# A graph block on eight cores: the softmax's exp moved behind the transposes, its sums to TensorE, new orders, and zeros multiplied in TensorE's gaps

### Which function is being tuned?

```python
h = maximum(layernorm(x), 0)
h = relu(adj @ (h @ Wg0 + bg0)); h = relu(adj @ (h @ Wg1 + bg1))
for p in 1..4:                       # windows of p steps, hidden size 128
    h[:, p-1::p] = lstm_last(Wih[p-1], Whh[p-1], bih[p-1], bhh[p-1], windows(h, p))
x = x + h
h = maximum(layernorm(x), 0)
q, k, v = split(h @ W)               # 4 heads of 32
scores = q @ k.T / sqrt(32) + where(adj == 0, -inf, 0)
x = x + softmax(scores) @ v
```

### What does the change do?

The exp is taken apart. GpSimd subtracts each row's extreme from the masked, negated scores (NS), TensorE transposes the differences, and ScalarE takes the exp of a whole head from PSUM on its way to SBUF. The sums over the keys are products with a matrix of ones on TensorE (DN), which land already transposed and repeated over a head's 32 rows; VectorE takes their reciprocal (RC) from PSUM. The row sums, their transposes (RB), the copies (PC, RD) and the widened reciprocal are gone. All orders are new; the attention's maxima (MX) now all follow the last layer norm. Products of zeros (bf16, 512 columns) are added: two more at the start, two after the first `rstd`, and seven before five stages of the attention.

```diff
-WARM_UP = 10
+WARM_UP, WARM_UP_LATE = 12, 2
...
 ORDER["tensor"], from the last LSTM steps on, after the change:
+        ("h", 1, 9, 1), ("T2", 1, 0), ("V", 0, 0), ("x", 1, 10, 0), ("T1", 0, 1), ("Q", 0, 0), ("h", 1, 10, 0),
+        ("x", 1, 10, 1), ("h", 1, 10, 1), ("T2", 0, 1), ("V", 1, 0), ("K", 0, 0), ("K", 0, 1), ("T1", 1, 1),
+        ("Q", 0, 1), ("K", 1, 0), ("Q", 1, 0), ("S", 0, 0), ("T2", 1, 1), ("Q", 1, 1), ("S", 0, 1), ("K", 1, 1),
+        ("PT", 0, 2), ("S", 1, 0), ("PT", 0, 5), ("PT", 0, 1), ("PT", 0, 4), ("V", 0, 1), ("PT", 0, 0), ("PT", 0, 7),
+        ("PT", 0, 6), ("S", 1, 1), ("PT", 0, 3), ("PT", 1, 1), ("PT", 1, 2), ("PT", 1, 3), ("PT", 1, 0), ("PT", 1, 4),
+        ("DN", 0, 1), ("PT", 1, 5), ("PT", 1, 6), ("DN", 1, 0), ("PT", 1, 7), ("AV", 0, 1), ("DN", 1, 1),
+        ("DN", 0, 0), ("V", 1, 1), ("AV", 0, 0), ("AV", 1, 0), ("AV", 1, 1),
 ORDER["scalar"], its end:
+        ("KC", 1, 0), ("QC", 1, 0), ("HN", 1, 1), ("QC", 1, 1), ("KC", 1, 1), ("EX", 0, 2), ("EX", 0, 5),
+        ("EX", 0, 1), ("EX", 0, 4), ("VC", 0, 1), ("EX", 0, 0), ("EX", 0, 7), ("EX", 0, 6), ("EX", 0, 3),
+        ("EX", 1, 1), ("EX", 1, 2), ("EX", 1, 3), ("EX", 1, 0), ("EX", 1, 4), ("EX", 1, 5), ("EX", 1, 6),
+        ("EX", 1, 7), ("VC", 1, 1),
 ORDER["vector"], its end:
+        ("BN", 0, 1), ("u", 1, 10), ("NM", 0, 1), ("c", 1, 10), ("X2", 1, 2), ("hh", 1, 10), ("X2", 1, 3),
+        ("BN", 1, 1), ("NM", 1, 1), ("MX", 0, 1), ("MX", 0, 0), ("MX", 0, 3), ("MX", 0, 2), ("MX", 0, 5),
+        ("MX", 0, 4), ("MX", 0, 6), ("MX", 0, 7), ("MX", 1, 0), ("MX", 1, 1), ("MX", 1, 2), ("MX", 1, 3),
+        ("MX", 1, 4), ("MX", 1, 5), ("MX", 1, 6), ("MX", 1, 7), ("RC", 0, 1), ("RC", 1, 0), ("OUT", 0, 1),
+        ("RC", 1, 1), ("RC", 0, 0), ("OUT", 0, 0), ("OUT", 1, 0), ("OUT", 1, 1),
 ORDER["gpsimd"]:
+        ("PW1", 0, 0), ("PW1", 0, 1), ("PW1", 1, 0), ("PW1", 1, 1), ("W", 0), ("W", 1), ("W", 2), ("PW2", 0, 0),
+        ("PW2", 1, 0), ("PW2", 0, 1), ("PW2", 1, 1), ("NS", 0, 1), ("NS", 0, 0), ("NS", 0, 2), ("NS", 0, 5),
+        ("NS", 0, 4), ("NS", 0, 6), ("NS", 0, 7), ("NS", 1, 0), ("NS", 1, 1), ("NS", 0, 3), ("NS", 1, 2),
+        ("NS", 1, 3), ("NS", 1, 4), ("NS", 1, 5), ("NS", 1, 6), ("NS", 1, 7),
...
+KEEP_WARM = {("T2", 0, 1): 2, ("T2", 1, 1): 1, ("Q", 1, 1): 2, ("K", 1, 1): 1, ("PT", 0, 2): 1}
...
+                elif name == "NS":
+
+                    s, n = stage[1:]
+                    b, head = unit(n)
+                    pool.wait_ge(*was_read(("S", s, n)))
+                    for qt in range(HALF_T):
+                        last = nc.gpsimd.tensor_scalar(probs[:, s, n, qt, :], probs[:, s, n, qt, :], neg_max[:, s, b, qt, head:head + 1], None,
+                                                       ALU.subtract)
+                    last.then_inc(logit_ready[s], 1)
...
+            pe.wait_ge(rstd1_ready[0], 1)
+            for _ in range(WARM_UP_LATE):
+                mm(gate_ps[1][:, 1, :], warm[:, 0:P], warm[:], start=True, stop=True)
             pe.wait_ge(ident_ready, 1)
             for stage in ORDER["tensor"]:
                 name, s = stage[:2]
+                for _ in range(KEEP_WARM.get(stage, 0)):
+                    mm(claim(stage), warm[:, 0:P], warm[:], start=True, stop=True)
...
                 elif name == "PT":
 
-                    pe.wait_ge(probs_ready[s], ordinal("scalar", ("EX", s, stage[2])))
+                    pe.wait_ge(logit_ready[s], ordinal("gpsimd", ("NS", s, stage[2])))
...
                     for n in range(HEADS):
                         pe.wait_ge(*was_read(("PT", s, HEADS * b + n)))
+                    if name == "DN":
+                        pe.wait_ge(ones_ready, 1)
                     for kt in range(HALF_T):
-                        pe.wait_ge(*was_read(("V", s, kt)))
+                        if name == "AV":
+                            pe.wait_ge(*was_read(("V", s, kt)))
                         for head in range(HEADS):
                             rows = slice(head * HD, (head + 1) * HD)
-                            last = mm(dst[rows, 0:T], v_nat[:, s, kt, b, rows], probs_t[:, s, b, head, kt * T:(kt + 1) * T],
-                                      start=kt == 0, stop=kt == HALF_T - 1, skip_group_check=True)
+                            last = mm(dst[rows, 0:T], v_nat[:, s, kt, b, rows] if name == "AV" else ones[:],
+                                      probs_t[:, s, b, head, kt * T:(kt + 1) * T], start=kt == 0, stop=kt == HALF_T - 1, skip_group_check=True)
...
-                    nc.scalar.activation(probs_t[:, s, b, head, :], bank_of(use), ACT.Copy).then_inc(*release(use))
+                    nc.scalar.activation(probs_t[:, s, b, head, :], bank_of(use), ACT.Exp, scale=-1.0).then_inc(*release(use))
...
                 elif name == "RC":
+                    use = ("DN", s, stage[2])
+                    dve.wait_ge(*was_filled(use))
+                    nc.vector.reciprocal(sum_rec[:, s, stage[2]], bank_of(use)[:, 0:T]).then_inc(*release(use))
...
-                    dve.wait_ge(*was_read(("RB", s, b)))
-                    tt(y_t[:, s, b, :], bank_of(use)[:, 0:T], y_t[:, s, b, :], ALU.mult).then_inc(*release(use))
+                    dve.wait_ge(*was_read(("DN", s, b)))
+                    tt(y_t[:, s, b, :], bank_of(use)[:, 0:T], sum_rec[:, s, b], ALU.mult).then_inc(*release(use))
```

More of the change, by code:

```diff
@@ L101 @@
         ("ga", 1, 4, 0), ("ga", 1, 4, 1), ("th", 1, 4), ("ga", 0, 6, 0), ("ga", 0, 6, 1), ("th", 0, 6),
[11 rows of a table removed]
[10 rows of a table added]
     ],
     "vector": [
[18 rows of a table removed]
-        ("OUT", 0, 0), ("OUT", 1, 1), ("OUT", 1, 0),
[16 rows of a table added]
+        ("RC", 1, 1), ("RC", 0, 0), ("OUT", 0, 0), ("OUT", 1, 0), ("OUT", 1, 1),
     ],
     "gpsimd": [
-        ("PW1", 0, 0), ("PW1", 0, 1), ("PW1", 1, 1), ("PW1", 1, 0), ("W", 1), ("W", 0), ("W", 2), ("PW2", 0, 0),
-        ("PW2", 0, 1), ("PW2", 1, 0), ("PW2", 1, 1),
[4 rows of a table added]
     ],
     "sync": [
-        ("store", 0, 1), ("store", 0, 0), ("store", 1, 1), ("store", 1, 0),
+        ("store", 0, 1), ("store", 0, 0), ("store", 1, 0), ("store", 1, 1),
     ],
 }
+KEEP_WARM = {("T2", 0, 1): 2, ("T2", 1, 1): 1, ("Q", 1, 1): 2, ("K", 1, 1): 1, ("PT", 0, 2): 1}
 def ordinal(engine, stage, *kinds):
@@ L267, in graph_block @@
         probs = sb("probs", [P, STREAMS, UNITS, HALF_T, T])
-        neg_max, prob_sum, sum_rec = (sb(n, [P, STREAMS, SB, HALF_T, HEADS]) for n in ("neg_max", "prob_sum", "sum_rec"))
+        neg_max = sb("neg_max", [P, STREAMS, SB, HALF_T, HEADS])
         wait_carrier = sb("wait_carrier", [P, STREAMS * UNITS])
         probs_t = sb("probs_t", [P, STREAMS, SB, HEADS, HALF_T * T])
-        rec_wide = sb("rec_wide", [P, STREAMS, SB, HALF_T, HEADS, HD])
+        ones, sum_rec = sb("ones", [P, HD]), sb("sum_rec", [P, STREAMS, SB, T])
         y_t = sb("y_t", [P, STREAMS, SB, T])
@@ L279, in graph_block @@
             sem(n) for n in ("adj_q_in", "wih_in", "wih_rest_in", "whh_in", "whh_rest_in", "lstm_b_in", "qkv_w_in"))
-        warm_ready, zeroed, ident_ready = (sem(n) for n in ("warm_ready", "zeroed", "ident_ready"))
+        warm_ready, zeroed, ident_ready, ones_ready = (sem(n) for n in ("warm_ready", "zeroed", "ident_ready", "ones_ready"))
         bias_step, gate_bias_ready, mask_ready = sem("bias_step"), sem("gate_bias_ready"), sem("mask_ready")
@@ L292, in graph_block @@
             sems("x2_ready"), [[sem(f"ln2_step{s}_{n}") for n in range(PARTS)] for s in range(STREAMS)], sems("veps2_ready"), sems("rstd2_ready"))
-        probs_ready, rec_step, rec_ready = sems("probs_ready"), sems("rec_step"), sems("rec_ready")
+        logit_ready = sems("logit_ready")
         y_ready, stored = sems("y_ready"), sem("stored")
@@ L384, in _ @@
                                     pattern=[[-1, P]], channel_multiplier=1).then_inc(ident_ready, 1)
+            nc.gpsimd.memset(ones[:], 1.0).then_inc(ones_ready, 1)
             for stage in ORDER["gpsimd"]:
@@ L584, in _ @@
                     last.then_inc(*fill(stage))
-                elif name == "RB":
-                    b = stage[2]
-                    pe.wait_ge(rec_ready[s], ordinal("vector", ("RC", s, b)))
-                    dst = claim(stage)
-                    for qt in range(HALF_T):
-                        last = nc.tensor.transpose(dst[:, qt * P:(qt + 1) * P], rec_wide[:, s, b, qt].rearrange("p h d -> p (h d)"), ident[:])
-                    last.then_inc(*fill(stage))
                 else:
@@ L671, in _ @@
                                          ACT.Copy).then_inc(*release(use))
-                elif name == "EX":
-                    b, head = unit(stage[2])
-                    act.wait_ge(*was_read(("S", s, stage[2])))
-                    for qt in range(HALF_T):
-                        last = nc.scalar.activation(probs[:, s, stage[2], qt, :], probs[:, s, stage[2], qt, :], ACT.Exp, scale=-1.0,
```

(23 more changed lines are left out.)

### What does the profiler show before the change?

One profiled execution on the slowest core, in us unless ns is written; L12 is line 12 of the kernel. 1 busy time (PEld: TensorE's weight loads), 2 busy tenths in 40 slices (PEclk: granted clock), 3 DMA queues, 4 the chain that ended last, 5 costly groups with the idle time before them and its releaser, 6 DMA issues.

```text
span 95.3 us, 2004 instructions; the slowest of 8 cores (90.3 to 95.3 us)
## 1 busy us (share of the span) xinstructions
PE 83.5 (88%) x608; PEld 69.4 (73%) x608; DVE 70.3 (74%) x274; ACT 63.7 (67%) x204; POOL 11.9 (12%) x21
## 2 busy tenths in 40 slices
PE   5923997999999899999999999998599994999960
PEld 1303795899899799999999998776268873866720
DVE  1049659258799994856987979775968999999980
ACT  1504260158698959887867777473996899999910
POOL 3005799200000000000020000220020000000000
PEclk9997599999999999999999999999966999999999
DMA  2698996000000000000000000000000000002022
GB/s 20 227 254 159 292 415 256 6 0 0 10 0 0 3 0 0 0 7 0 0 0 0 0 0 7 3 0 0 3 0 0 0 7 0 0 0 65 0 86 80
DMA packets 2602, 4.53 MB, mean 48 GB/s; under 512 B 416, under 2 KB 1568, under 8 KB 2592
## 3 DMA queue, kind: packets, MB, share of 16 engines
q1 hardware_dynamic: 2160, 3.88, 13.7%
q10 hardware_dynamic: 432, 0.52, 1.9%
HBM read 3.88 MB, written 0.52 MB: 46 GB/s over the span
## 4 chain that ended last, share of the span: by engine, by line
PE 55%; ACT 18%; DVE 13%; DMA 5%; issue 4%; POOL 1%; DVEq 0%; ACTq 0%
PE gate_ps L496 11%; ACT probs L677 8%; PE gate_ps L531 8%; PE gate_ps L493 6%; DMA xn<-x_nat 5%; ACT gate L648 4%; PE work_ps L444 4%; PE work_ps L463 4%; PE gate_ps L583 3%; PE work_ps L603 2%; PE work_ps L551 2%; PE gate_ps L510 2%; PE gate_ps L571 2%; PE work_ps L571 2%; ACT tanh_c L655 2%
## 5 line engine op out<-in xcount | busy, mean ns | idle before, releaser
L648 ACT ACTIVATE gate<-gate_ps,gate_bias 128x128 f32<-128x128 f32 (+2 forms) x78 | 26.4, 413 | 7.1 <-PE gate_ps L531 4.8
L496 PE MATMUL gate_ps<-h_t,wih 128*128 128x128 f32 (+1 forms) x104 | 17.0, 296 | 0.1
L677 ACT ACTIVATE probs<-probs,neg_max 128x256 f32<-128x256 f32 x32 | 15.9, 511 | 0.6 <-DVE neg_max L849 0.6
L496 PEld LDWEIGHTS gate_ps<-h_t,wih 128*128 128x128 f32 x104 | 14.7, 189 | 0.7 <-issue 0.4
L531 PE MATMUL gate_ps<-h_step,whh 128*128 128x128 f32 (+1 forms) x80 | 12.8, 294 | 0.0
L531 PEld LDWEIGHTS gate_ps<-h_step,whh 128*128 128x128 f32 x80 | 10.8, 190 | 0.8 <-issue 0.3
L655 ACT ACTIVATE tanh_c<-cell 128x256 f32<-128x256 f32 (+2 forms) x22 | 7.8, 360 | 3.1 <-DVE cell L781 2.1
L404 POOL TENSOR_TENSOR rstd<-veps,minus_half 128x2 f32<-128x2 f32 x4 | 2.8, 690 | 51.4 <-DVE veps L704 51.4
L444 PE MATMUL work_ps<-adjt,h_nat 128*128 128x256 f32 x12 | 4.1, 475 | 3.3 <-ACT h_nat L627 3.3
L677 ACT ACTIVATION_READ_ACCUMULATOR probs<-probs,neg_max 128x1 f32 x32 | 6.5, 203 | 0.0
L849 DVE CUSTOM_DVE_ANT_0 probs<-work_ps,mask 128x256 f32<-128x256 f32 x16 | 6.0, 420 | 0.0
(11 more groups left out here) (140 smaller groups left out, 194.0 us busy)
## 6 DMA issues: line engine op xcount, KB each, us to landing
wih<-wih_t SPq DMA_DIRECT2D x2, 512.0 KB, 9.5
whh<-whh_t SPq DMA_DIRECT2D x1, 512.0 KB, 10.5
xt<-x_t SPq DMA_DIRECT2D x1, 512.0 KB, 10.8
out<-y_t SPq DMA_DIRECT2D x4, 128.0 KB, 1.8
adjt<-adj_t ACTq DMA_DIRECT2D x1, 256.0 KB, 5.5
xn<-x_nat SPq DMA_DIRECT2D x2, 128.0 KB, 5.5
xn<-x_nat ACTq DMA_DIRECT2D x2, 128.0 KB, 6.3
gcn<-gcn_w SPq DMA_DIRECT2D x1, 256.0 KB, 6.5
```

The lines of the kernel that those rows point to most:

```text
L496: last = mm(gate_ps[s][:, part, at:at + n], wih[:, p - 1, g, :], window(s, i), start=first, stop=FIRST[i], skip_group_check=True)
L648: nc.scalar.activation(gate[:, s, i % 2, g, 0:n], gate_ps[s][:, part, at:at + n], ACT.Tanh, bias=gate_bias[:, p - 1, g:g + 1], scale=(1.0 ...
L677: last = nc.scalar.activation(probs[:, s, stage[2], qt, :], probs[:, s, stage[2], qt, :], ACT.Exp, scale=-1.0, bias=neg_max[:, s, b, qt, h ...
```

### How long did it take before?

| stretch of core 7, us | TensorE busy | VectorE | ScalarE | GpSimd | granted TensorE clock |
|---|---|---|---|---|---|
| 0 to 20 | 14.90 | 10.09 | 5.47 | 9.11 | 0.91 |
| 20 to 40 | 19.66 | 16.06 | 16.49 | 0.00 | 1.00 |
| 40 to 55 | 15.00 | 11.44 | 11.41 | 0.69 | 1.00 |
| 68 to 72 | 3.43 | 2.80 | 4.00 | 0.69 | 0.72 |
| 72 to 76 | 4.00 | 3.95 | 2.95 | 0.00 | 0.85 |
| 76 to 80 | 3.48 | 3.79 | 4.00 | 0.00 | 1.00 |
| 80 to 84 | 3.30 | 3.92 | 3.98 | 0.00 | 1.00 |
| 84 to 88 | 3.88 | 3.93 | 4.00 | 0.00 | 1.00 |
| 88 to 92 | 4.00 | 3.74 | 2.97 | 0.00 | 1.00 |

### Did it help?

New time over old: 1.145, so slower.

The kernel after took 111.23 us (median, 110.55 to 111.87) beside 97.11 us for the kernel before: a ratio of 1.145, interval 1.136 to 1.153. It is slower by 14.1 us, and the time lies far above the forecast range of 92.0 to 99.5. The ratios in this document leave out runs in which one die was slowed or which lay over 1.5% above the fastest; in experiments 1 and 4 that leaves two of ten runs, and the median of all ten stands somewhat above the ratio.

The account below looks back on a forecast made before the run. The last third was held to be set by ScalarE, then TensorE; afterwards maxima end at 84 us, transposes at 85.2, and 6.4 us of TensorE work at 91.6 instead of 92.2. Predicted 95.6 us, range 92.0 to 99.5.

Parts of the forecast that it names:

- The size of GpSimd's subtraction: In the attention, GpSimd's subtraction of 256 columns takes 0.37 us, 0.75 per head, just under VectorE's pace.
- a pace of 0.9 for VectorE: Attention's maxima: two passes per head at 0.42 us with 0.06 for the memset, 14.4 us for 16 heads.
- The way to the other side: GpSimd's subtractions run at the two-input rate, 0.64 us each, 20.5 us for 16 heads, time 102 us; slower: chance 0.24.
- The recurrence's earlier end: It ends about 2 us before 69.2, as two maxima no longer stand ahead of it in VectorE's queue.
- The start: Zeros keep the clock up, so the first product (2.05 us at the lower clock) and its followers save about 1 us.
- ScalarE left the path: In the last third, 16 exp passes over 512 columns remain on ScalarE, 9.6 us, off the path.
- The sums on TensorE: In the attention TensorE gains four sums at 1.04 us each and loses four transposes of the reciprocals: net 3 us.
- 0.6 us earlier: At the end, TensorE's seven pieces behind the last transposes, 6.4 us, finish at 91.6 us instead of 92.2.
- The microsecond from the clock: About a microsecond more gained if TensorE's clock stays up at 68 to 76 us, where 0.72 and 0.85 were granted.

Follow-up runs that it names:

- experiments 1 and 4: Against the kernel after: the first leaves out GpSimd's subtractions, 98.74 us; the other does too and puts copies in place of the reciprocals, 97.98 us.

### Why was the prediction wrong?

The main cause: the kernel after took 111.2 us instead of 97.1 because its 32 subtractions with a scalar per row, 256 columns each, take 922 ns each on GpSimd and stand one behind the other between VectorE's maxima and TensorE's transposes. They fill the chain of waits from 69.28 to 98.09 us, 28.8 us with no gap. With them left out, and the transposes waiting for the maxima alone, the kernel took 98.74 us: by the ratios to the kernel before (1.145 with them, 0.997 without) 14.3 us go away, all of the loss; by the medians 12.5 of 14.1. With the same subtraction as one two-input instruction of 512 columns per head, at 1046 ns instead of 2 x 922, it took 100.06 us.

The traces, one execution of each kernel with all its cores, say the same without the start of the kernel, which differs from core to core. This is the time behind the recurrence, from the last addition into x to the last addition of the output:

| kernel | us, over the eight cores |
|---|---|
| before | 22.9 to 23.9 |
| after | 41.6 to 41.7 |
| after, subtractions left out | 28.3 |
| after, one two-input subtraction per head | 29.6 to 29.7 |
| after, copies in place of the reciprocals | 40.7 to 40.9 |
| after, both left out | 27.4 to 27.5 |

Point by point:

- **The size of GpSimd's subtraction was the step that failed.** It was put at 0.37 us, half of a one-input cast of 512 columns (0.61) and some overhead. It measured 0.922, two and a half times that. GpSimd needs 1.8 us per head against VectorE's 0.70 and so sets the pace; the forecast had it at 0.75, just under a pace of 0.9 for VectorE. In the Trainium skill, GPSIMD Engine Reference, the selection table of section 4.1 holds one-input elementwise work to be roughly at line rate. This case's trace disagrees for this form: 3.6 ns per column (922 over 256), where the cast takes 1.2 (610 over 512) and VectorE's pass over 256 columns 1.6 (420 over 256).
- **The way to the other side was named, and too small.** It was the same mechanism at the rate of a two-input subtraction, 0.64 us for 256 columns, and gave 102 us. The true form is slower than the two-input one: 111.2 us. Where the two-input form was really used, the time was 100.06 us. The same reference, section 2.1, gives about 2.5 cycles per element for two inputs; at its 1.2 GHz 512 columns are an estimated 1.07 us, and the trace agrees with 1.046; with both operands dense it took 1.276.
- **VectorE beside it isn't the reason.** The 32 durations lie between 918 and 930 ns, the same from 80 to 84 us, where VectorE is idle. Nor is it the scalar per row, or only for 75 ns: a constant in its place still took 847 ns, and 110.34 us in all. No run tells a fixed cost per instruction from a cost per column.
- **The recurrence's earlier end was under-sized.** It was to come 2 us earlier by its own orders and 1 us by the start. The transposes ahead of the last layer norm ended 3.8 us earlier (65.83 against 69.67), of which the recurrence's own length makes 3.5, from its first product with the hidden state to the last addition into x (39.0 us before, 35.4 to 35.5 after, on every core). The maxima began at 68.35 instead of the forecast 69.5, and went at 0.70 us per head where nothing held them, not 0.9: a pass takes 0.42 us, but the next starts 0.35 after it.
- **The start: the clock held, but not on the core that counts.** The products of zeros behind the first `rstd` were to hold the clock and save about 1 us. From 9 to 11 us the granted clock was 0.50 or 0.51 on four of the eight cores before the change, and on one after it, the slowest. The recurrence began at 26.9 us instead of 28.6 on the median core, but on the slowest at 29.3 instead of 29.8. There TensorE had been idle from 5.84 to 7.51 us, and the first product took 1.96 us instead of 2.05. As the time is that of the slowest core, little came of it. No run leaves out the zeros alone, so it is not shown that they held the clock on the other seven. On the slowest core the clock fell again later: 0.50 from 84 to 88 us, after TensorE had waited for GpSimd.
- **ScalarE left the path as forecast.** 16 exps of 512 columns at 0.597 us, 9.5 us in all (forecast 9.6), and TensorE waited for none of them in the last third; its waits there were for GpSimd. With the subtractions left out some exps stand in the chain again, and TensorE waited 0.3 us for them.
- **The sums on TensorE cost what was forecast**, 1.0 us each, but the end did not come 0.6 us earlier. Without the subtractions the part behind the recurrence still took 28.3 us against 23.9, and that uses up the recurrence's 3.5 us. In that kernel TensorE was busy for all of the 12 us from 80 to 92. Of the 4.4 us the reciprocals make 0.9. The rest was not taken apart by a run: the sums less the transposes they replace (3 us), the products of zeros, and attention work that now all stands behind the last layer norm are the candidates.
- **The microsecond from the clock was priced rightly.** Before the change the clock fell to between 0.50 and 0.55 from 70 to 72 us on four of the eight cores, and these took 23.9 us behind the recurrence, the other four 22.9 to 23.0. With the subtractions left out it stayed at 1.00 there on all eight, and the gain went into the longer rest.
- **The reciprocal had no price in the forecast.** From PSUM it took 1.74 us for 256 columns, where an elementwise product of that size took 0.42 us, and two stand in the chain at the end for 3.38 us. With copies in their place the kernel took 110.14 us, 1.1 us less, a difference within the intervals; the traces give 0.9 us on every core. TensorE's last products end nearly as late, so it isn't more.
- **Order.** In TensorE's list the scores of the second stream stand behind transposes that wait for GpSimd, so VectorE idled 2.2 and 5.1 us ahead of two groups of maxima. That cost nothing here, as GpSimd never ran dry, nor did it with the two-input subtraction.

### What carries over to other kernels?

Price an operation by a row of the same engine and the same form of instruction; the number of tensors it reads says little on GpSimd, where a cast and a two-input form of 512 columns took 1.2 and 2.0 to 2.5 ns per column here, and a scalar form of 256 columns 3.3 to 3.6 (duration over columns). When an engine that was idle is put into the middle of a chain, write its pace per unit of work beside the pace of the engines on both sides, and give the forecast's range to the uncertainty of that one number if it has never been measured. When work is moved to the engine that closes the kernel, set it against what is freed elsewhere: here, without the subtractions, 4.4 us more at the end stood against 3.5 less in the recurrence. And where the time is that of the slowest core, look at that core in every run: here the clock held on seven of eight cores at the start, and the time hardly moved for it.

### What was not expected of the hardware?

On GpSimd a subtraction with a scalar per row took 922 ns for 256 columns and 847 with a constant, while a two-input subtraction of twice the columns, its second operand one value per row repeated with a zero stride, took 1046. That same two-input form with both operands dense took 1276 ns for 512 columns, so it ran 18% faster with the repeated operand (its result was float32, the dense one's the rounded kind, which may be part of it). VectorE's reciprocal of 256 columns took 1.74 us, four times its other passes of that size, where its reciprocal of 8 columns had taken 0.19.
